# Reordered gates and aggregation, the last graph in halves, and split 25-row loads in a graph network kernel

### What does this kernel compute?

```python
x = layernorm(x + adj @ (x @ W0) + b0)
x = layernorm(x + stage1(x, adj))          # grouped two-layer convolutions on 25 nodes
h = x @ Ww.T + Wb                          # attention
u = adj * exp(e[:, None] + f[None, :])     # e = h @ a1, f = h @ a2 + a_b
x = layernorm(x + (u / u.sum(2)) @ h)
x_conv = relu(bn2(conv17(relu(bn1(conv1(x))))) + x)
s = x @ Wse.T + bse                        # 3 numbers a node
P = exp(-|s_i - s_j|^2) * adj
x_nmp = P @ relu(x @ Wmsg.T + bmsg)        # the message product
gi, gh = concat(x_conv, x_nmp) @ Wih.T + bih, x @ Whh.T + bhh
r, z = sigmoid(gi_r + gh_r), sigmoid(gi_z + gh_z)
n = tanh(gi_n + r * gh_n)
out = layernorm((1 - z) * n + z * x)
```

### What was edited?

- In the repeating turn, gate n is issued directly behind gate r of the same turn, no longer at the start of the next one.
- The whole first aggregation (four pieces) stands ahead of conv1; before, conv1 stood between its halves. The copy of its result on ScalarE moves up with it.
- The output transposes stand behind the message's weight product and no longer behind the odd taps; that weight product uses other banks.
- Adjacency transposes 2 and 3 get other banks: 2 moves ahead of the gates, 3 stays behind them, and its split ends in the next turn.
- The last graph's gates and all behind them run in two halves of 256 nodes, and its store is two stores.
- The last operations of the first block on VectorE move into the second.
- The loads of 25 rows become loads of 16 and 9 rows, and thirteen loads of short rows move from ScalarE's queue to SyncE's.

```diff
+        AT_OF = [bank[0], bank[1], HN_BANK, bank[0]]
+        Z_HALF, R_HALF, N_HALF, Y_HALF = (MS_BANK, AT_BANK[0]), (CV_BANK, AT_BANK[1]), (SQ_BANK, AG_BANK), (X_BANK, HN_BANK)
+        def ms_banks(nxt):
+            return (MS_BANK if nxt else AG_BANK, AT_BANK[0])
...
# first block, SyncE
-                    sp.dma_start(adjP[NODES * j:NODES * (j + 1), :, :], rows[j, 0:NODES]).then_inc(q_adjP, 16)
+                    for lo, hi in ((0, 16), (16, NODES)):
+                        sp.dma_start(adjP[NODES * j + lo:NODES * j + hi, :, :], rows[j, lo:hi]).then_inc(q_adjP, 16)
...
                 x_tile(0)
+                for row, name, n in ((A1, "L2_gnn_a_w", 2), (WB, "L2_gnn_W_b", 1), (G1, "L3_gnn_bn1_g", 1),
...
+                    sp.dma_start(vrows[row:row + n, :], a[name].rearrange("(n d) -> n d", n=n)).then_inc(q_row, 16)
...
# first block, VectorE
-                    for k in LATE[gi]:
-                        rest_of_weights(k)
-                    add_group(gi)
+                    if gi < NG - 1:
+                        for k in LATE[gi]:
+                            rest_of_weights(k)
+                        add_group(gi)
...
# first block, TensorE, its last waits
-                pe.wait_ge(q_wlo, NW // 4)
+                pe.wait_ge(q_wlo, NW // 4 - 1)
                 pe.wait_ge(q_gb, 2)
-                pe.wait_ge(q_ob, NG)
...
# second block, VectorE
-                if prev:
-                    wait(dve, dv_t0, V(0))
-                    wait(dve, pe_gn, V(0))
-                    v.tensor_tensor(gh, SQ_BANK[:, :], gh, ALU.add).then_inc(dv_t, 1)
+                    wait(dve, dv_t0, V(0))
+                    wait(dve, pe_gn, V(0))
+                    v.tensor_tensor(gh, SQ_BANK[:, :], gh, ALU.add).then_inc(dv_t, 1)
+                if nxt and prev:
+                    split_rest(3, 2)
                 if cur:
                     wait(dve, ac_x3T, V(1))
                     wait(dve, pe_r, V(0))
                     v.tensor_tensor(x3T_lo[:, :], X_BANK[:, :], f(x3T_hi[:, :]), ALU.subtract).then_inc(dv_x3Tlo, 1)
+                    if not prev:
+                        finish_first_part()
...
+                if prev and not cur:
+                    wait(dve, ac_gh, V(0))
+                    gates_of(0)
+                    state_of(0)
+                    gates_of(1)
+                    sums_of(0)
+                    state_of(1)
+                    variance_of(0)
+                    sums_of(1)
+                    variance_of(1)
+                    hold(dve, o_out, outs)
+                    output_of(0)
+                    output_of(1)
+                    return
...
# second block, TensorE
+                if prev and not cur:
+                    wait(pe, dv_xclo, V(0))
+                    wait(pe, dv_P[3], V(0))
+                    for h in range(2):
...
+                        both = ((Z_HALF[h], 1), (R_HALF[h], 0))
+                        for o, k in both:
+                            part(o, HH + k, x3T_hi, x3T_lo, True, False)
+                            part(o, IH + 2 * k, xc_hi, xc_lo, False, False)
+                        pe.wait_ge(dv_nmplo, V(0))
+                        for (o, k), done in zip(both, (pe_z, pe_r)):
+                            part(o, IH + 2 * k + 1, nmp_hi, nmp_lo, False, True).then_inc(done, 1)
+                        part(N_HALF[h], IH + 4, xc_hi, xc_lo, True, False)
+                        part(N_HALF[h], IH + 5, nmp_hi, nmp_lo, False, True).then_inc(pe_gn, 1)
...
-                if prev:
-                    if cur:
-                        wait(pe, dv_y3, V(1))
-                    gate(SQ_BANK[:, :], of_inputs(2), pe_gn, 0)
...
-                    aggregate_inputs((0, 1))
+                    aggregate_inputs((0, 1, 2, 3)).then_inc(pe_agg1, 1)
...
                     three(pe, CV_BANK[:, :], w_hi[:, CONV1, :], w_lo[:, CONV1, :], x3T_hi[:, :], x3T_lo[:, :],
                           True, True).then_inc(pe_c1, 1)
-                if nxt:
-                    aggregate_inputs((2, 3)).then_inc(pe_agg1, 1)
...
-                    wait(pe, dv_w, V(0))
+                    if nxt:
+                        wait(pe, dv_w, V(0))
+                    else:
+                        wait(pe, dv_y3, V(1))
...
                     last.then_inc(pe_ms, 1)
+                if prev and nxt:
+                    wait(pe, dv_gy, V(0))
+                    for c in range(NC):
+                        last = t_.transpose(X_BANK[:, ch(c)], gy[:, ch(c)], ident[:, :])
+                    last.then_inc(pe_yT, 1)
...
+                    wait(pe, dv_conv, V(1))
+                    transpose_adjacency(2)
-                if cur:
+                if cur and nxt:
                     wait(pe, dv_xclo, V(1))
                     gate(MS_BANK[:, :], of_state(1) + of_inputs(1), pe_z, 1)
+                if cur and nxt:
+                    gate(CV_BANK[:, :], of_state(0) + of_inputs(0), pe_r, 1)
+                    wait(pe, dv_y3, V(2))
+                    gate(SQ_BANK[:, :], of_inputs(2), pe_gn, 1)
                 if new:
-                    for mc in range(2, NC):
-                        wait(pe, dv_aTlo[mc - 2], V(3))
-                        transpose_adjacency(mc)
-                if cur:
-                    gate(CV_BANK[:, :], of_state(0) + of_inputs(0), pe_r, 1)
+                    wait(pe, dv_aTlo[0], V(3))
+                    transpose_adjacency(3)
```

More of the change, by code:

```diff
@@ L254, in ch, with half @@
             return slice(c * 128, (c + 1) * 128)
+        def half(h):
+            return slice(h * HALF, (h + 1) * HALF)
         def bc(ap, n):
@@ L334, in _ @@
                 x_tile(0)
+                for row, name, n in ((A1, "L2_gnn_a_w", 2), (WB, "L2_gnn_W_b", 1), (G1, "L3_gnn_bn1_g", 1),
+                                     (BB1, "L3_gnn_bn1_b", 1), (M1, "L3_gnn_bn1_m", 1), (V1, "L3_gnn_bn1_v", 1),
+                                     (G2, "L3_gnn_bn2_g", 1), (BB2, "L3_gnn_bn2_b", 1), (M2, "L3_gnn_bn2_m", 1),
+                                     (V2, "L3_gnn_bn2_v", 1), (BIH, "L3_gnn_b_ih", 3), (BHH, "L3_gnn_b_hh", 3)):
+                    sp.dma_start(vrows[row:row + n, :], a[name].rearrange("(n d) -> n d", n=n)).then_inc(q_row, 16)
+                sp.dma_start(vrows[HB:NROWS, :], a["L1_gnn_b1"].rearrange("g (h d) -> (g h) d", h=2)).then_inc(q_row, 16)
                 for dst, src in ((fw[:, 0, :], a["L1_gnn_fusion_w"].partition_broadcast(128)),
@@ L348, in _ @@
                 for j in range(PJ):
-                    sp.dma_start(xP[NODES * j:NODES * (j + 1), :, :],
-                                 a["x"][1:B].rearrange(five, j=PJ)[j, 0:NODES]).then_inc(q_xP, 16)
+                    for lo, hi in ((0, 16), (16, NODES)):
+                        sp.dma_start(xP[NODES * j + lo:NODES * j + hi, :, :],
+                                     a["x"][1:B].rearrange(five, j=PJ)[j, lo:hi]).then_inc(q_xP, 16)
                 sp.dma_start(nat_c1[:, :], a["L3_gnn_conv1_w"].rearrange("o i k -> o (i k)")).then_inc(q_wt, 16)
@@ L419, in _ @@
                                   ).then_inc(q_cst, 16)
[L420 to L425, removed]
                 def copy_rows(t):
@@ L646, in _ @@
                 degrees(NODES, 0, NG, 1)
-                dve.wait_ge(q_adjP, 16 * PJ)
+                dve.wait_ge(q_adjP, 32 * PJ)
                 v.tensor_tensor(AB[0:R, 1:NT, :], adjP[0:R, :, 0:NODES], bc(EY[0:R], PT), ALU.add).then_inc(q_A1, 1)
@@ L937, in _ @@
                 last.then_inc(pe_agg1, 1)
-                pe.wait_ge(q_adjP, 16 * PJ)
+                pe.wait_ge(q_adjP, 32 * PJ)
                 transpose_rows(0)
@@ L1083, in _ @@
             sp.sem_inc(f_in[0], 16)
+            sp.wait_ge(dv_fin, 2)
             sp.dma_start(fused_dram[1:B].rearrange("(t j) n d -> (j n) t d", j=PJ),
@@ L1103, in turn @@
                                  ).then_inc(f_in[par], 16)
-                if has(-1):
+                if has(-1) and not has(0):
+                    for h in range(2):
+                        sp.wait_ge(dv_out, V(0) + h)
+                        sp.dma_start(out_v[bass.ds(graph(-1), 1)].rearrange("a p c d -> p (a c) d")[:, 2 * h:2 * h + 2, :],
+                                     y_out[:, 2 * h:2 * h + 2, :]).then_inc(o_out, 16)
+                elif has(-1):
                     sp.wait_ge(dv_out, V(0))
@@ L1109, in _ @@
             over_graphs(sp, turn)
-            sp.wait_ge(o_out, 16 * (B + 1))
+            sp.wait_ge(o_out, 16 * (B + 2))
         @block.gpsimd
@@ L1138, in turn @@
                     inverse_root(V, 2, 1, 1)
-                if prev:
+                if prev and cur:
                     inverse_root(V, 0, 3)
+                elif prev:
+                    for h in range(2):
+                        pool.wait_ge(dv_ve[3], V(0) + h)
+                        g.tensor_tensor(rs[3][:, 2 * h:2 * h + 2], ve[3][:, 2 * h:2 * h + 2], neg_half[:, 0:2], ALU.pow
+                                        ).then_inc(po_rs[3], 1)
                 if nxt:
```

(150 more changed lines are left out.)

26 lines of the change are left out of this document (9 added, 17 removed).

### Where does the old version spend its time?

One profiled execution on the slowest core, in us unless ns is written; L12 is line 12 of the kernel. 1 busy time (PEld: TensorE's weight loads), 2 busy tenths in 40 slices (PEclk: granted clock), 3 DMA queues, 4 the chain that ended last, 5 costly groups with the idle time before them and its releaser, 6 DMA issues.

```text
span 610.4 us, 11668 instructions
## 1 busy us (share of the span) xinstructions
PE 582.8 (95%) x3587; PEld 490.6 (80%) x3587; DVE 490.5 (80%) x1836; ACT 313.7 (51%) x638; POOL 112.2 (18%) x123
## 2 busy tenths in 40 slices
PE   7898989999999999999999999999999999999892
PEld 6896978878979797978788887979797978888672
DVE  4587948797988888888979798888888897979754
ACT  2306635546464656464554647465646465464431
POOL 3211120212112120212021211212021202121100
PEclk9899989999999999999999999999999999999996
DMA  6980050012030303030301102030303030000000
GB/s 188 288 261 2 1 187 2 2 35 72 1 105 0 104 0 104 0 104 0 104 0 51 53 14 90 0 104 0 104 0 104 0 104 1 19 2 18 1 18 17
DMA packets 33092, 34.46 MB, mean 56 GB/s; under 512 B 1452, under 2 KB 22323, under 8 KB 32938
## 3 DMA queue, kind: packets, MB, share of 16 engines
q1 hardware_dynamic: 32724, 33.99, 17.7%
q10 hardware_dynamic: 342, 0.15, 0.1%
HBM read 29.75 MB, written 4.39 MB: 56 GB/s over the span
## 4 chain that ended last, share of the span: by engine, by line
PE 42%; issue 23%; DVE 15%; POOL 4%; ACT 3%; DVEq 1%; POOLq 0%; ACTq 0%
PE bank L249 5%; PE bank L251 5%; PE bank L250 5%; PE pair L249 5%; PE pair L250 4%; PE pair L251 4%; PE bank L1618 4%; POOL rs L1119 4%; PE pair L1554 2%; DVE st L1255 2%; DVE x L1272 2%; PE bank L1521 2%; DVE mv L1261 1%; ACT aT_hi L1154 1%; PE bank L1559 1%
## 5 line engine op out<-in xcount | busy, mean ns | idle before, releaser
L1119 POOL TENSOR_TENSOR rs<-ve,neg_half 128x4 f32<-128x4 f32 (+1 forms) x61 | 58.1, 953 | 322.6 <-DVE ve L1267 289.8
L249 PE MATMUL bank<-cd_hi,w_hi 128*128 128x256 f32 x272 | 77.7, 286 | 0.0
L250 PE MATMUL bank<-cd_lo,w_hi 128*128 128x256 f32 x272 | 76.7, 282 | 0.0
L251 PE MATMUL bank<-cd_hi,w_lo 128*128 128x256 f32 x272 | 76.6, 282 | 0.0
L1618 PE MATMUL bank<-P,msg 128*128 128x512 f32 x128 | 58.7, 601 | 1.9 <-issue 1.0
L249 PEld LDWEIGHTS bank<-cd_hi,w_hi 128*128 128x128 f32 x272 | 51.5, 189 | 1.5
L249 PE MATMUL pair<-aT_hi,x_hi 128*128 128x512 f32 x128 | 52.1, 407 | 0.6 <-DVE x_lo L763 0.3
L250 PEld LDWEIGHTS bank<-cd_lo,w_hi 128*128 128x128 f32 x272 | 51.3, 189 | 1.3
L251 PEld LDWEIGHTS bank<-cd_hi,w_lo 128*128 128x128 f32 x272 | 51.4, 189 | 0.0
L251 PE MATMUL pair<-aT_hi,x_lo 128*128 128x512 f32 x128 | 50.7, 396 | 0.0
L250 PE MATMUL pair<-aT_lo,x_hi 128*128 128x512 f32 x128 | 50.6, 395 | 0.0
(11 more groups left out here) (335 smaller groups left out, 1508.5 us busy)
## 6 DMA issues: line engine op xcount, KB each, us to landing
adj_nat<-in_adj_dram SPq DMA_DIRECT2D x16, 1024.0 KB, 5.9
x_nat<-in_x_dram SPq DMA_DIRECT2D x16, 256.0 KB, 3.0
out_dram<-y_out SPq DMA_DIRECT2D x16, 256.0 KB, 2.3
xt<-in_x_dram SPq DMA_DIRECT2D x3, 1280.0 KB, 12.1
hw<-in_L_gnn_W_dram SPq DMA_DIRECT2D x2, 640.0 KB, 7.0
xt<-in_L_gnn_conv_w_dram SPq DMA_DIRECT2D x1, 1088.0 KB, 8.8
aT<-in_adj_dram SPq DMA_DIRECT2D x5, 150.0 KB
nat_ih<-in_L_gnn_w_ih_dram SPq DMA_DIRECT2D x1, 384.0 KB, 6.5
```

The lines of the kernel that those rows point to most:

```text
L249: nc.tensor.matmul(o, lh, rh, start=start, stop=False)
L250: nc.tensor.matmul(o, lh, rl, start=False, stop=False)
L251: return nc.tensor.matmul(o, ll, rh, start=False, stop=stop)
L1119: g.tensor_tensor(rs[i][:, 0:n], ve[i][:, 0:n], neg_half[:, 0:n], ALU.pow).then_inc(po_rs[i], 1)
```

### What were the times without the change?

| what | value |
| --- | --- |
| median of 3 runs | 615.73 us (610.5 to 617.93) |
| profiled execution, its own time | 612.51 us |
| its span | 610.4 us |
| TensorE matmul busy (PE) | 582.8 us, 95% |
| VectorE busy (DVE) | 490.5 us, 80% |
| ScalarE busy (ACT) | 313.7 us, 51% |
| GpSimd busy (POOL) | 112.2 us, 18% |

### What did the forecast say?

TensorE was taken to set the pace in the turns (busy 437.42 of 440 us), so only the ends could move: 2 + 1.1 + 3.2 = 6.3 us off 615.7 gives about 609.4 us, range 603.0 to 615.5.

### Did it help?

Change in run time: -3.3%.

The kernel after took 594.85 us, the median of 4 runs (594.24 to 595.86), against 614.44 us before (610.5 to 617.93): a ratio of 0.9673, 95% interval 0.9637 to 0.971, so 3.3% faster. The profiled execution took 594.41 us with a span of 592.6 us (before 612.51 and 610.4).

The account below looks back on a forecast made before the run.

Parts of the forecast that it names:

- the two ends: Prologue, last full graph and tail, where TensorE does idle: 2 + 1.1 + 3.2 = 6.3 us less.
- a new order of the turns can win at most 2.6 us: Repeating part, 120 to 560 us: TensorE busy 437.42 of 440 us, so reordering the same matmuls wins at most 2.6 us.
- The feared side: Turns: conv1 waits 1.3 us for the state's split in 15 turns, 19 us lost, about 629 us; chance 0.05 (slower by over 2%).
- The prologue: Start of the kernel: 2 us counted of the 5.4 us TensorE stands at adj's rows and the block border.
- The wait for 25-row loads: Prologue: TensorE stands 2.7 us for rows of adj; split loads may shorten it, unproved.
- the wait at the border of the blocks: Prologue: TensorE stands 2.7 us between the two blocks; moving VectorE's last operations past it may shorten it, unproved.
- The tail in halves: Behind the last gate r: halves instead of whole-tile operations end near 604.5 instead of 607.71, 3.2 us less.
- the root: Tail, on GpSimd: counted at the same 1.01 us after the change.
- the message's weight product of the last full graph: Last full graph: on other banks the product no longer waits for gu, 1.1 us less.

### Why was the prediction wrong, point by point?

The forecast was 609.4 us, from 6.3 us saved at the two ends and none in the turns; the kernel took 594.85.

**The step that failed: a new order of the turns can win at most 2.6 us.** It was read from TensorE's matmul busy time, 437.42 of 440 us. The turns won 8.21 us, the largest term of the whole result: 0.59 us in each of 14. The matmul record lasts about 0.4 us while the next matmul can start 0.23 us later, so short waits lie under the records. The weight loads of the same engine showed them: in every turn 0.55 us ahead of the transposes of the state x, waiting for the layer norm, and 0.2 us ahead of one adjacency transpose; after the change both are gone. The Trainium skill (Perfetto Trace Analysis, opening note) says that matmul busy time is a bad measure because matmuls are pipelined; this trace agrees, 437.42 before and 437.80 after for turns of 32.95 and 32.36 us.

**The main cause** of the outcome is the faster turn, 8.21 of the span's 17.80 us, and of the faster turn it is gate n behind gate r: these products fill the wait for the layer norm. With gate n and the addition behind it put back, everything else changed, the turn took 32.88 us, only 0.07 below the old 32.95, and the 0.55 us wait was back. But gate n pays only together with two other moves, because it had covered something in its old place. Moved alone in the old kernel it made the turn 33.41 us: conv1 then waited about 1 us for the split of the state. With the whole first aggregation ahead of conv1 as well the turn was 33.34: now the message's weight product waited about 1 us for the bank that the old state's update still read. With the addition behind gate n also moved ahead of the state's split the turn was 32.55. These three moves carry 0.39 of the 0.59 us. The other 0.2 us fit the wait of the adjacency transpose, which was still there in that run and is gone with the whole change; no run changed that part alone. It is worth 0.2 us only beside gate n's move: with gate n back, that wait was gone as well and the turn won 0.07, because TensorE then stood longer at the layer norm.

**The feared side.** The prediction's way to a slower kernel was a wait of conv1 for the split of the state. It does not occur in the turns of the changed kernel. The same wait is what gate n meets when moved alone, for another reason than the one feared: the adjacency split had not moved there, but gate n's matmuls no longer stood ahead of conv1.

**The prologue was sized 2 us, and gave 5.05.** The wait for 25-row loads and the wait at the border of the blocks were both counted in part for want of proof, and the clock was left out. At the border TensorE's idle time fell by 1.4 us, and the clock stayed at 1.00 where it had been 0.55; putting VectorE's last operations back into the first block cost 3.03 us (1.44 by the later start, 1.59 behind it, where the clock was 0.68), so both belong to that move. The rest, 2.07 us by the start of the first block's last group of matmuls (74.87 against 72.80), lies ahead of the border. TensorE's waits for the two loads of adjacency only went from 0.4 and 2.7 us to one of 2.2 us, and the products on the rows start 0.70 us earlier (16.20 against 16.90); most of the gain is the clock behind them, 1.00 against 0.68 from 15 to 20 us, at which the next two groups of matmuls took 2.04 us against 3.49. Putting the unsplit loads back cost 5.69 us up to the second block's first message product, more than these 2.07: the clock from 20 to 30 us was 0.56 in that run and 0.99 in the profile of the old kernel.

**The end.** The tail in halves was sized well: 3.2 us forecast, 3.48 measured, although the root, counted at an unchanged 1.01 us, took 0.70 on half the nodes. For the message's weight product of the last full graph on another bank 1.1 us were forecast; that wait is gone and its stretch is 1.06 us shorter, but the agreement is luck. The wait ahead of conv1 in the same stretch grew from 0.7 to 1.9 us, so the two waits together went from 1.8 to 1.9; what shrank is 1.0 us of idle time ahead of the message product, which the forecast did not count. Which of the moves took that away is not shown.

### What carries over to other kernels?

When TensorE looks full, ask its weight loads what they waited for and measure the period of a turn: here a wait of 0.55 us in a turn of 33 lay hidden under overlapping matmul records, and filling it, with the moves that this took, was worth 0.39 us a turn in the old kernel. Before moving work into a wait, look at what it covers where it stands: here one move alone made the turn longer (33.41 us against 32.95), two still did (33.34), and only three paid (32.55). An idle stretch of TensorE can cost more than its own length through the clock behind it: at the border of the blocks a start 1.44 us later cost 3.03.

### What was not expected of the hardware?

- The loads of 25 rows held the DMA engines' busy share at 0.3 for about 1.4 us while 16 + 9 rows did not, although the split needs ten issues instead of five (4.80 us of SyncE's queue against 2.28).
- After a wait of about 2.7 us near 17 us the clock from 20 to 30 us was 0.99 in one profile, 0.59 and 0.56 in two others. The kernel without that wait kept 1.00 in its profile, and its times spread over 1.6 us (594.24 to 595.86) where the old kernel's spread over 7.4 (610.5 to 617.93). That the clock behind this wait makes the spread is a reading of these profiles, not a test. The split loads bring a wait for graph 0's adjacency instead, and it is not safe either: in three profiles it took 2.2, 2.8 and 3.3 us, and the clock from 10 to 15 us was 1.00, 1.00 and 0.71.
